# A third and fourth PSUM bank for maximum and score tiles, and one bank for a unit's projections

## What was changed

Jobs that lie in projection banks are no longer put on the two banks strictly in turn. The projections of units 2 and 3 and the transposed maxima from unit 1 on all lie on bank 0; the opening, the closing and the output projections still alternate. The maximum tiles of units 1 and 2 go round three banks (the two of their own and projection bank 1), those of unit 3 round four (both projection banks too), unit 0's round the same four as before. The scores of unit 3 go round four banks, the two of scores and the two of maximum tiles. ScalarE's copy of a projection is moved from behind a group's four exponentials to behind the second, VectorE's subtraction of it from the next group into the same one, behind two reductions. In unit 3 the product with ones comes right behind that with V, as in the other units.

```diff
+        jobs = alternating(OPENING + [("m", 0), ("v", 7)], 1)
         for u in range(1, UNITS):
-            job_names += [("p", u + 1, i) for i in range(4)] * (u + 1 < UNITS) + [("m", u)]
...
+            jobs += [(("p", u + 1, i), 0) for i in range(4)] * (u + 1 < UNITS) + [(("m", u), 0)]
+        jobs += alternating([("o", i) for i in O_GROUP.values()], 1)
...
         def max_bank(u, i):
 
-            return (maxp + score)[i % 4] if u == 0 else maxp[i % 2]
+            return max_ring(u)[i % len(max_ring(u))]
+
+        def max_ring(u):
+
+            return maxp + score if u == 0 else maxp + proj[1:2] if u < UNITS - 1 else maxp + proj
+
+        def score_bank(u, i):
+
+            ring = score + maxp if u == UNITS - 1 else score
+            return ring[i % len(ring)]
+
+        def score_passed(u, i):
+
+            return max(STILES * u + i - 1, 0) if u < UNITS - 1 else STILES * u + max(i - 3, min(i - 1, 0))
...
-                        if u + 2 < UNITS:
-                            for i in tiles_made(j):
-                                high(b, u + 2, i)
+                            if u + 2 < UNITS and h == 1:
+                                for i in tiles_made(j):
+                                    high(b, u + 2, i)
...
-                        for i in due[0:3]:
+                        for i in due[0:2]:
                             reduce_tile(u + 1, i)
...
-                        if u + 2 < UNITS and j:
-                            for i in tiles_made(j - 1):
+                        if u + 2 < UNITS:
+                            for i in tiles_made(j):
                                 low(b, u + 2, i)
-                        for i in due[3:]:
+                        for i in due[2:]:
                             reduce_tile(u + 1, i)
...
-                    free = max_free[n % 2]
-                    pe.wait_ge(free.sem, free.at(b, n // 2 if u else max(n // 2 - 1, 0)))
...
+                    pe.wait_ge(max_free.sem, max_free.at(b, MTILES * u + max(i + 1 - len(max_ring(u)), 0)))
...
-                    pe.wait_ge(exp_done.sem, exp_done.at(b, max(i - 1, 0)))
...
+                    pe.wait_ge(exp_done.sem, exp_done.at(b, score_passed(u, i)))
...
                             if n >= LAG and h == 1:
                                 weigh(n - LAG, False)
-                            if n >= LAG and h == (3 if u == UNITS - 1 else 1):
                                 weigh(n - LAG, True)
```

More of the change, by code:

```diff
@@ L239, in attend @@
         xt_low = signal("xt_low", KT)
-        proj_full = [signal(f"proj_full{i}", JOBS // 2, AHEAD // 2) for i in range(2)]
-        proj_free = [signal(f"proj_free{i}", JOBS // 2, AHEAD // 2) for i in range(2)]
         part_high = signal("part_high", NPROJ, 4)
@@ L247, in attend @@
         max_full = signal("max_full", UNITS * MTILES)
-        max_free = [signal(f"max_free{i}", UNITS * MTILES // 2) for i in range(2)]
+        max_free = signal("max_free", UNITS * MTILES)
         max_step = signal("max_step", UNITS)
@@ L298, in attend, with alternating, on_bank @@
                       ("v", 4), ("v", 5)]
-        job_names = OPENING + [("m", 0), ("v", 7)]
+        LAST_CLOSING = [name for name in CLOSING if name[0] in "ox"]
+        def alternating(names, first):
+            return [(name, (first + n) % 2) for n, name in enumerate(names)]
+        jobs = alternating(OPENING + [("m", 0), ("v", 7)], 1)
         for u in range(1, UNITS):
-            job_names += [("p", u + 1, i) for i in range(4)] * (u + 1 < UNITS) + [("m", u)]
[L302 to L305, removed]
+            jobs += [(("p", u + 1, i), 0) for i in range(4)] * (u + 1 < UNITS) + [(("m", u), 0)]
+        jobs += alternating([("o", i) for i in O_GROUP.values()], 1)
+        last_jobs = jobs + alternating(LAST_CLOSING, 0)
+        jobs += alternating(CLOSING, 0)
+        ahead_jobs = alternating(AHEAD_JOBS, 1)
+        assert len(jobs) == JOBS and len(ahead_jobs) == AHEAD
+        def on_bank(of, bank):
+            return [name for name, at in of if at == bank]
+        proj_full, proj_free = [[signal(f"proj_{state}{i}", len(on_bank(jobs, i)), len(on_bank(ahead_jobs, i)))
+                                 for i in range(2)] for state in ("full", "free")]
         def place_of(b, name):
-            names = AHEAD_JOBS if b is None else last_names if isinstance(b, int) else job_names
-            n = names.index(name)
-            return n % 2, n // 2
+            of = ahead_jobs if b is None else last_jobs if isinstance(b, int) else jobs
+            bank = dict(of)[name]
+            return bank, on_bank(of, bank).index(name)
         def wait_job(eng, b, sems, name):
@@ L672, in one_pass @@
                             act.wait_ge(score_full.sem, score_full.at(b, 4 * n + h + 1))
-                            nc.scalar.activation(probs[:, 4 * (n % PROBS) + h, c:BANK], score[h % 2][:, c:BANK],
+                            nc.scalar.activation(probs[:, 4 * (n % PROBS) + h, c:BANK], score_bank(u, 4 * j + h)[:, c:BANK],
                                                  ACT.Exp, scale=SCALE).then_inc(exp_done.sem, 1)
-                        if u + 2 < UNITS:
-                            for i in tiles_made(j):
-                                high(b, u + 2, i)
+                            if u + 2 < UNITS and h == 1:
+                                for i in tiles_made(j):
+                                    high(b, u + 2, i)
                         if u + 1 < UNITS and j == MAX_GROUPS[u > 0][1]:
@@ L724, in reduce_tile @@
                     tiles = max_bank(u, i)[:, 0:len(heads) * cols].rearrange("p (h c) -> p h c", c=cols)
-                    n = MTILES * u + i
-                    dve.wait_ge(max_full.sem, max_full.at(b, n + 1))
+                    dve.wait_ge(max_full.sem, max_full.at(b, MTILES * u + i + 1))
                     nc.vector.tensor_reduce(tile_max[:, j, heads[0]:heads[-1] + 1, qb], tiles, AX.X, ALU.max)\
-                        .then_inc(max_free[n % 2].sem, 1)
+                        .then_inc(max_free.sem, 1)
                 def unit_max(u):
                     half = BANK // P
-                    for s in max_free:
-                        dve.wait_ge(s.sem, s.at(b, MTILES // 2 * (u + 1)))
+                    dve.wait_ge(max_free.sem, max_free.at(b, MTILES * (u + 1)))
                     if u:
@@ L954, in max_tile @@
                     qb, heads, j, cols, diag = MAX_TILES[i]
-                    n = MTILES * u + i
                     bank = max_bank(u, i)
-                    free = max_free[n % 2]
-                    pe.wait_ge(free.sem, free.at(b, n // 2 if u else max(n // 2 - 1, 0)))
-                    if n == 2:
+                    pe.wait_ge(max_free.sem, max_free.at(b, MTILES * u + max(i + 1 - len(max_ring(u)), 0)))
+                    if u == 0 and i == 0:
                         pe.wait_ge(exp_done.sem, exp_done.at(b, 0))
+                    if u == 1 and i == len(maxp):
+                        wait_job(pe, b, proj_free, ("v", ROWT - 1))
+                    if u == UNITS - 1 and i == len(maxp):
+                        wait_job(pe, b, proj_free, ("p", u, 3))
                     for place, h in enumerate(heads):
@@ L974, in score_tile @@
                     t, kb = SCORE_GROUPS[j]
-                    i = STILES * u + 4 * j + h
+                    i = 4 * j + h
                     c = column(kb, t)
                     c0 = min(c, BANK - 256)
-                    pe.wait_ge(exp_done.sem, exp_done.at(b, max(i - 1, 0)))
-                    nc.tensor.matmul(score[h % 2][:, c0:BANK], k_st[u % SETS][0:3 * DH + 1, h, kb * P:(kb + 1) * P],
+                    pe.wait_ge(exp_done.sem, exp_done.at(b, score_passed(u, i)))
+                    nc.tensor.matmul(score_bank(u, i)[:, c0:BANK], k_st[u % SETS][0:3 * DH + 1, h, kb * P:(kb + 1) * P],
                                      q_st[u % SETS][0:3 * DH + 1, h, t * BANK + c0:(t + 1) * BANK],
@@ L1016, in output @@
                     bank, full = begin(b, ("o", tb))
+                    if tb == 0:
+                        pe.wait_ge(max_free.sem, max_free.at(b, UNITS * MTILES))
                     pe.wait_ge(y_low.sem, y_low.at(b, tb + 1))
@@ L1079, in one_pass @@
                             wait_job(pe, b, proj_free, ("v", ROWT - 2))
-                            wait_job(pe, b, proj_free, ("v", ROWT - 1))
                             pe.wait_ge(dest_ready.sem, dest_ready.at(b, 0))
```

## What the kernel has to compute

```python
# x: (8, 1024, 512), 16 heads of 32, 8 experts, all float32
def attention(x):
    Q, K, V = x @ W_Q.T, x @ W_K.T, x @ W_V.T        # then split into 16 heads
    attn = einsum('bhqd,bhkd->bhqk', Q, K) / sqrt(32)
    attn = where(causal, attn, -inf)
    y = einsum('bhqk,bhkd->bhqd', softmax(attn), V)
    return heads_joined(y) @ W_O.T

def ffn(x):
    logits = x @ router_w.T + router_b
    weights, top1 = max(softmax(logits)), argmax(softmax(logits))
    return (x @ expert_w[top1].T + expert_b[top1]) * weights

x = layernorm(x + attention(x))
x = layernorm(x + ffn(x))
```

## The kernel as it stood

| | before |
|---|---|
| time, median of 3 runs | 2839.43 us (2835.78 to 2843.49) |
| profiled execution, its own time | 2852.97 us |
| its span | 2851.2 us |
| PE (TensorE matmul) busy | 2597.9 us (91%) |
| DVE (VectorE) busy | 1404.0 us (49%) |
| ACT (ScalarE) busy | 1038.3 us (36%) |
| POOL (GpSimd) busy | 869.3 us (30%) |
| mean granted TensorE clock | 0.950 of full speed |

### Profiler output for the unedited kernel

One profiled execution on the slowest core, in us unless ns is written; L12 is line 12 of the kernel. 1 busy time (PEld: TensorE's weight loads), 2 busy tenths in 40 slices (PEclk: granted clock), 3 DMA queues, 4 the chain that ended last, 5 costly groups with the idle time before them and its releaser, 6 DMA issues. The chain is left out here.

```text
span 2851.2 us, 50322 instructions
## 1 busy us (share of the span) xinstructions
PE 2597.9 (91%) x15360; PEld 1606.0 (56%) x15361; DVE 1404.0 (49%) x2587; ACT 1038.3 (36%) x2089; POOL 869.3 (30%) x1532
## 2 busy tenths in 40 slices
PE   2999999999999999999999999999999999926998
PEld 2654575447554765466544755476546654425887
DVE  2555345634554366434653455336643565236665
ACT  2244423441345224432344134522443244413333
POOL 2222232223222232323222322323232321233665
PEclk9998999999999999999999999999999999958999
DMA  8422152314331242215231433124221421035443
GB/s 288 123 77 65 60 162 67 100 50 121 113 90 53 67 150 71 82 48 159 71 93 53 127 105 90 56 71 148 69 98 41 141 70 61 23 117 170 146 155 118
DMA packets 131017, 282.97 MB, mean 99 GB/s; under 512 B 33026, under 2 KB 42242, under 8 KB 128452
## 3 DMA queue, kind: packets, MB, share of 16 engines
q1 hardware_dynamic: 100920, 208.62, 24.1%
q0 software_dynamic: 28304, 70.64, 8.2%
q10 hardware_dynamic: 1536, 0.53, 0.1%
HBM read 133.04 MB, written 47.53 MB: 63 GB/s over the span
## 5 line engine op out<-in xcount | busy, mean ns | idle before, releaser
L673 ACT ACTIVATE probs<-score 128x512 f32<-128x512 f32 (+3 forms) x1536 | 708.8, 490 | 869.4 <-PE score L979 858.3
L727 DVE TENSOR_REDUCE tile_max<-maxp 128x1 f32<-128x512 f32 (+3 forms) x1072 | 678.4, 657 | 583.0 <-PE maxp L968 430.4
L979 PE MATMUL score<-q_stack,k_stack 97*128 97x512 f32 (+2 forms) x1536 | 589.3, 414 | 31.4 <-ACT probs L673 29.6
L964 PE MATMUL maxp<-k_stack,q_stack 96*128 96x512 f32 (+2 forms) x1360 | 522.4, 412 | 47.0 <-DVE tile_max L727 43.4
L920 PE MATMUL proj<-xt,w_qk 128*128 128x512 f32 x1536 | 462.8, 418 | 60.3 <-DMA w_qk<-w_qk_parts 49.9
L544 POOL TENSOR_SCALAR_AFFINE_SELECT probs<-probs 128x256 f32<-128x256 f32 x512 | 209.0, 409 | 871.7 <-ACT probs L673 871.5
L964 PEld LDWEIGHTS maxp<-k_stack,q_stack 96*128 96x128 f32 x1360 | 270.8, 199 | 275.7 <-DVE tile_max L727 141.4
L979 PEld LDWEIGHTS score<-q_stack,k_stack 97*128 97x128 f32 x1536 | 291.4, 198 | 232.8 <-ACT probs L673 184.2
L920 PEld LDWEIGHTS proj<-xt,w_qk 128*128 128x128 f32 x1536 | 296.4, 199 | 116.0 <-DMA w_qk<-w_qk_parts 49.6
L999 PE MATMUL y_ps<-probs,v 128*32 128x512 f32 (+3 forms) x3072 | 337.0, 512 | 1.8 <-DVE rows L751 1.4
L999 PE MATMUL den_ps<-probs,ones_f 128*32 128x512 f32 (+3 forms) x3072 | 330.2, 503 | 0.0
(11 more groups left out here) (136 smaller groups left out, 2137.7 us busy)
## 6 DMA issues: line engine op xcount, KB each, us to landing
w_qk<-w_qk_parts SPq DMA_DIRECT2D x64, 512.0 KB, 3.6
q_stack<-w_vo_parts SPq DMA_DIRECT2D x16, 2048.0 KB, 8.0
q_stack<-parts SPq DMA_DIRECT2D x512, 64.0 KB, 2.4
k_stack<-parts SPq DMA_DIRECT2D x512, 64.0 KB, 2.3
got<-dispatched SPq DMA_DIRECT2D x75, 257.0 KB, 2.7
xt_raw<-x_t SPq DMA_DIRECT2D x32, 512.0 KB, 4.1
q_stack<-parts POOLq DMA_DIRECT2D x256, 64.0 KB, 2.3
k_stack<-parts POOLq DMA_DIRECT2D x256, 64.0 KB, 2.3
```

Of the source, the lines that this page charges most:

```text
L673: nc.scalar.activation(probs[:, 4 * (n % PROBS) + h, c:BANK], score[h % 2][:, c:BANK], ACT.Exp, scale=SCALE).then_inc(exp_done.sem, 1)
L727: nc.vector.tensor_reduce(tile_max[:, j, heads[0]:heads[-1] + 1, qb], tiles, AX.X, ALU.max)\
L964: mm = nc.tensor.matmul(bank[:, place * cols:to], q_st[u % SETS][0:3 * DH, h, qb * P:(qb + 1) * P], k_st[u % SETS][0:3 * DH, h, j * BANK:j ...
L979: nc.tensor.matmul(score[h % 2][:, c0:BANK], k_st[u % SETS][0:3 * DH + 1, h, kb * P:(kb + 1) * P], q_st[u % SETS][0:3 * DH + 1, h, t * BAN ...
```

## Expected

TensorE with its stalls was taken to bound the attention; about 3 us (maximum tiles), 1 to 2 (scores) and 2 (clock) made about 6 us a batch, 48 in eight, less a few for new waits: 2796 us, range 2765 to 2832.

## Timing with the edit

Faster: a run takes 4.3% less time than it did.

The kernel took 2717.02 us (median of 4 runs, 2714.48 to 2720.42) against 2840.15 us before; the ratio is 0.9568, with a 95% interval of 0.9551 to 0.9585. The forecast was 2796 us, in a range of 2765 to 2832: faster was right, by 44 us instead of 123.

What follows compares the result with a forecast made beforehand.

Steps and rivals of the forecast that it cites:

- That TensorE, with its stalls, bounds the attention: Units 2 and 3 of a middle batch: TensorE busy 47.41 of 50 and 43.10 of 45 us, so only stalls can shrink.
- the waits listed for TensorE, about 9 us a batch: Whole program: waits of 43.4 us for maximum banks and 29.6 us for score banks over eight batches, which the change touches.
- About 3 us a batch for maximum tiles: Units 1 to 3: third or fourth maximum banks remove about 3 us a batch of TensorE's waits for reductions.
- 1 to 2 us a batch for unit 3's scores: Unit 3: four score banks instead of two remove 1 to 2 us a batch of TensorE's waits.
- A third of unit 2's lost clock given back, 2 us: Unit 2: four banks bridge most of the 1.62 us division stall, returning 2 of some 7 us lost to clock.
- The single projection bank as the strongest danger: Units 0 and 1: draining it stalls TensorE about 0.5 us at each of 6 projections, ending near 2855 us; slower: 0.08.

## Looking back

### Why the prediction had the direction right and the size wrong

**The main cause.** TensorE stalled on buffers that it shares with one reader, far more than the profile's list of its waits showed, and more banks took these stalls out: 3.1 and 2.2 us a batch in units 0 and 1, and 4.5 us in unit 3, there together with the products that were put side by side (the banks without them gave 1.3). (A unit lasts here from its first exponential to the next unit's first.) With the maximum tiles put back on two banks and all else left, units 0 and 1 returned from 55.3 and 55.4 to 58.7 and 58.7 us a batch; with unit 3's scores put back on two banks, unit 3 went from 37.5 to 44.9 us, and in each case the kernel from 2717 to about 2782 us. Unit 2's 5.2 us came mostly from the clock, as told below. With 2.5 us in closing and opening this is some 17 us a batch between the two profiles, where the forecast added up about 6.

**That TensorE, with its stalls, bounds the attention: borne out.** The two windows that were read for this, 50 and 45 us, begin 8 and 12 us before units 2 and 3 do; over the units themselves TensorE was busy for 50.46 of 54.0 and 41.40 of 41.7 us, which changes nothing. All four units got shorter with VectorE's and ScalarE's busy time as it was (in unit 0 of the fourth batch VectorE 29.86 and 29.32 us, ScalarE 24.41 and 24.58).

**The step that failed: the waits listed for TensorE, about 9 us a batch, were taken as all that more banks could touch.** Matmul rows are pipelined and their ends are modelled, so a weight load (the loading of a matmul's fixed operand, a row of its own in the profile) that waits for a bank can lengthen the row of the matmuls around it and leave no gap: in unit 3 before the change two scores whose second weight load waited 0.25 us for an exponential have a row of 0.93 us and no listed wait, where two others have 0.73. In unit 3 before the change the listed waits of matmuls for a score bank were under 0.1 us a batch, and the weight loads ahead of scores waited 13.5 us in one batch's unit. This is the view of waits of that unit before the change (releaser, us in total, times, longest us):

```profile
PEld score L979 <- ACT probs L673: 13.5, 26, 0.8
```

and after it, where scores go to the maximum banks too:

```profile
PEld maxp L1004 <- ACT probs L698: 5.8, 9, 0.8
...
PEld score L1004 <- ACT probs L698: 0.8, 4, 0.3
```

Part of such a wait is hidden behind running matmuls, so neither the 13.5 us nor its fall of 6.9 us is the 4.5 us gained; but these rows show that there was something to gain where the list of the matmuls' waits had nothing. The Trainium skill's page "Perfetto Trace Analysis", section "Identifying the Most-Contended Engine", says that matmul busy time is not a good measure of how close TensorE is to its roofline, and to use the share of its peak arithmetic (MFU) and the busy share of weight loads instead. The trace agrees as to matmuls: matmuls were busy 91% of the span before and after, while the span fell by 4.8% and the share of weight loads rose from 56% to 58%.

**About 3 us a batch for maximum tiles: too small.** Units 0 and 1 alone gave 5.3 us. The listed waits for a maximum bank in them had been 3.0 us a batch, and 0.6 us stayed, a fall of 2.4 us; the rest did not stand in that list.

**1 to 2 us a batch for unit 3's scores: 4.5 us, and a partner was overlooked.** The forecast gave the adjacent products no part. At a clock of 1.00, four score banks with the products apart left unit 3 at 40.5 us, against 41.8 before; the products together with two banks made it 43.8; both made it 37.5. So the two parts give more together than apart; that is shown, while the reason is read from the rows and not tested by itself. The product with ones had been the filler in which a score waited for its exponential, so that taking it out of there cost 2 us with two banks. With four banks no filler is needed, and a group changes between scores and products twice instead of four times; weight loads of unit 3 were idle for 18.3 us in the fourth batch with the products together, and for 23.0 us (40.50 less 17.52) with them apart.

**A third of unit 2's lost clock given back, 2 us: about 5.** The full speed lost to the half clock in unit 2 fell from 7.0 to 1.9 us a batch; the mechanism was right, the size was off. With the maximum tiles on two banks the same fall left 3.6 us of time. With two banks and the division in its old place the 1.62 us wait stood in all eight batches, and unit 2 took from 49.6 us in a batch at a granted clock of 1.00 to 55.5 us in one at 0.85. The half clock behind the wait is the larger price, up to 5.9 us against 1.62. What took the wait away was not only the bank, as forecast: VectorE's softmax division, which blocks the reductions, also moved one reduction earlier. With two banks the earlier division held unit 2 at 50.6 us; with four banks and the late division it was 49.4 us. Either one is enough. The Trainium skill's page "TensorE: Matmul & The Clock Gate", section "Terms", puts the penalty of a half clock at half the time spent in it. By that rule, as an estimate, 0.85 over 55.5 us would cost 8.3 us. The measurement says less: 5.9 us between those two batches.

**The single projection bank as the strongest danger: it did not come about.** With the two maximum banks back and the single projection bank kept, unit 0 was 0.3 us and unit 1 1.1 us longer than before, at a granted clock of 1.00; the danger had been put at 0.5 us for each of six projections a batch, 3 us, and a loss of clock on top.

**Not foreseen at all: 2.5 us a batch in closing and opening**, whose work the change leaves as it was but for some 12 products of unit 3 that now run before its last exponential. Its full speed lost to the half clock went from 4.9 to 2.7 us a batch in the clock records. No run took this apart, so it stays open which edit is behind it; in the runs of single parts the stretch was 92.0 to 93.9 us, and the longest had the most half clock.

### What to carry to other kernels

Before a change of buffers is sized, take a stage at full clock and look at the idle time of TensorE's weight loads in it, and who ends that idle time: it moved as the stage did (in the fourth batch by 3.1 us for 3.1 in unit 0, 2.1 for 2.3 in unit 1 and, with 12 more weight loads in the window, 5.2 for 4.2 in unit 3), where the matmuls' own waits showed half or nothing. When two parts of a change serve the same stretch, count them together: four banks and adjacent products gave 4.3 us as a pair at full clock, and 1.3 and -2.0 us alone. And price a wait with the clock that may fall behind it, not by its length.

### What the hardware showed that was not expected

The same wait at the same place does not always bring the half clock. With 1.62 us of wait in eight batches, unit 2 ran at 0.85 in one and at 1.00 in another, with identical work. A longer wait can be followed by less half clock: after the change TensorE stands still for 2.83 us in unit 2, and the clock of that unit is 0.97 (in the fourth batch 3.4 us at half clock, against 13.7 us behind the 1.62 us before the change). This is a new wait that running ahead laid open, as the timeline of the changed kernel shows, ScalarE first and then TensorE:

```profile
1119.34 1.06 ACT L630 ACTIVATE xt<-xt_raw 128x1024 fp32r<-128x1024 f32 x1 [2.79 <-DMA xt_raw<-x_t]
1120.30 2.25 ACT L698 ACTIVATE probs<-score 128x512 f32<-128x512 f32 x4
...
1120.93 0.50 PE L1004 MATMUL score<-q_stack,k_stack 97*128 97x512 f32 x1 [2.83 <-ACT probs L698]
```

ScalarE's copy of the next batch's input waits 2.79 us for its load, the exponentials queue behind it, and TensorE waits for them. That is why the listed waits for a score bank rose from 29.6 to 49.4 us while the kernel got faster. This wait still costs something: the last batch has no next input to load, and there unit 2 took 44.9 us at a granted clock of 1.00, against 49.2 to 50.5 us in the other seven. With the maximum tiles put back on two banks that last batch's unit 2 took 47.3 us, also at 1.00, so that four banks gain 2.4 us there, against 1.6 us on the mean of all batches.

The spread of the kernel before goes with the clock: of seven runs of the kernel before on one chip the shortest took 2815.00 us at a mean granted clock of 0.968 and the longest 2847.90 us at 0.952.
